# Attention scores from one product of the query and key weights, in a fused attention and mixture-of-experts kernel

### What does this kernel compute?

```python
xn = layernorm(x)                                  # x: (8, 512, 128)
Q, K, V = xn @ Wq + bq, xn @ Wk + bk, xn @ Wv + bv # 128 x 128 each
attn = softmax(Q @ K.T / sqrt(128)) @ V            # per batch, 512 x 512 scores
# 8 experts, the best 2 of each row, 176 hidden; and one shared expert, 352 hidden
out = x + attn + routed(xn) + sigmoid(xn @ w_s) * shared(xn)
```

### Which lines change?

With q = x Wq + bq and k = x Wk + bk, the score of a query row i and a key row s is, up to a term that is the same for all s, (x_i Wq Wk^T + bq Wk^T) x_s^T. The kernel forms Wq Wk^T once at the start (steps WT and WM), makes the queries with it, and uses the normalised rows themselves as keys. The term that depends on the query row alone shifts a whole row of scores; it is made as one more column of the values' product and added to the negated maximum. The scores become three products of halves, and the queries are kept in two halves. `ORDER` is replaced by another list of the same streams without the step K.

```diff
-        att += of("K Q" + " -AV -AA" * (b > 0) + " S0 S1 E0 E1 S2 S3 E2 E3 PI T0 T1 T2 T3", b)
+        att += of("Q" + " -AV -AA" * (b > 0) + " S0 S1 E0 E1 S2 S3 E2 E3 PI T0 T1 T2 T3", b)
...
 ORDER = """
-    M1 W1 M1 N1 M1 N1 M1 W1 X1 N1 M1 X1 F2 N1 F1 A2 X2 A1 F4 A2 F3 A1 F1 V1 A1 F3 A1 V1 F1 V1 F2 M1 H1
+    M2 N1 M1 N2 M1 V1 W1 X1 W1 N1 M1 W2 X1 A1 X1 F1 V1 F2 H3 M1 X1 H1 F4 A1 F3 N1 A1 F1 A1 V1 A3 F2 H1
...
+            def keep_turned_weights():
+                act.wait_ge(s_wt, 1)
+                nc.scalar.activation(hT[:, 0:2 * D], bank("WT", 0)[:, 0:2 * D], ACT.Copy).then_inc(s_wtk, 1)
+
+            def product_hi():
+                act.wait_ge(s_wm, 1)
+                nc.scalar.activation(wv_hi[:, VG - 1:VG], bank("WM", 0)[:, D + 3:D + 4], ACT.Copy, scale=SCALE)
+                nc.scalar.activation(wm_hi[:], bank("WM", 0)[:, 0:D], ACT.Copy, scale=SCALE).then_inc(s_wmhi, 1)
...
-            def keep_keys(b):
-                act.wait_ge(s_k, b + 1)
-                nc.scalar.activation(kT[:], bank("K", b), ACT.Identity, bias=bqk[:, 1:2]).then_inc(s_kk, 1)
...
+                nc.scalar.activation(qT_hi[:], bank("Q", b), ACT.Identity, bias=bqs[:]).then_inc(s_qhi, 1)
...
+            def product_lo():
+                made = bank("WM", 0)
+                dve.wait_ge(s_wmhi, 1)
+                nc.vector.scalar_tensor_tensor(out=wv_lo[:, VG - 1:VG], in0=made[:, D + 3:D + 4], scalar=SCALE,
+                                               in1=wv_hi[:, VG - 1:VG].bitcast(F32), op0=ALU.mult, op1=ALU.subtract)
+                nc.vector.tensor_scalar(bqs[:], made[:, D:D + 1], SCALE, None, ALU.mult)
+                nc.vector.tensor_scalar(rowc[:], made[:, D + 5:D + 6], SCALE, None, ALU.mult)
+                nc.vector.scalar_tensor_tensor(out=wm_lo[:], in0=made[:, 0:D], scalar=SCALE, in1=wm_hi[:].bitcast(F32),
+                                               op0=ALU.mult, op1=ALU.subtract).then_inc(s_wmlo, 1)
+
+            def queries_lo(b):
+                dve.wait_ge(s_qhi, b + 1)
+                nc.vector.scalar_tensor_tensor(out=qT_lo[:], in0=bank("Q", b), scalar=bqs[:], in1=qT_hi[:].bitcast(F32),
+                                               op0=ALU.add, op1=ALU.subtract).then_inc(s_qlo, 1)
...
             def row_max(b, j):
                 dve.wait_ge(s_sc, b * TJ + j + 1)
                 nc.vector.tensor_reduce(nmax[:, j:j + 1], bank(f"S{j}", b), AX.X, ALU.max, negate=True).then_inc(s_max, 1)
+                dve.wait_ge(s_max, b * TJ + j + 1)
+                dve.wait_ge(s_rowk, b + 1)
+
+                nc.vector.scalar_tensor_tensor(out=drop[:, j:j + 1], in0=nmax[:, j:j + 1], scalar=rowk[:, b, j:j + 1],
...
             def values(b, c):
                 r = b % RING
                 if b == 0:
-                    pe.wait_ge(s_wqlo, 1)
+                    pe.wait_ge(s_wvlo, 1)
+                    pe.wait_ge(s_wmlo, 1)
...
             def scores(b, j):
...
-                nc.tensor.matmul(bank(f"S{j}", b), qT[:, tile(b, j)], kT[:], start=True, stop=True).then_inc(s_sc, 1)
+                three(bank(f"S{j}", b), qT_hi[:, tile(b, j)], qT_lo[:, tile(b, j)], xT_hi[:, r], xT_lo[:, r]).then_inc(s_sc, 1)
...
-            def keys(b):
+            def turn_weights():
+                pe.wait_ge(s_front, 16)
+                wait_bank("WT", 0)
+                nc.tensor.transpose(bank("WT", 0)[:, 0:D], wq_raw[:, 0:D], ident)
+                nc.tensor.transpose(bank("WT", 0)[:, D:2 * D], wq_raw[:, D:2 * D], ident).then_inc(s_wt, 1)
+
+            def weights_product():
+
+                o = bank("WM", 0)
+                wait_bank("WM", 0)
+                pe.wait_ge(s_wtk, 1)
+                pe.wait_ge(s_bqc, 1)
+                nc.tensor.matmul(o[:, 0:D], wqT, wkT, start=True, stop=True, skip_group_check=True)
+                nc.tensor.matmul(o[:, D:D + 2], wkT, bqk, start=True, stop=True, skip_group_check=True)
+                nc.tensor.matmul(o[:, D + 2:D + 4], wqT, bqk, start=True, stop=True, skip_group_check=True)
+                nc.tensor.matmul(o[:, D + 4:D + 6], bq_cols, bqk, start=True, stop=True, skip_group_check=True).then_inc(s_wm, 1)
+
+            def queries(b):
                 r = b % RING
                 if b == 0:
-                    pe.wait_ge(s_wqlo, 1)
+                    pe.wait_ge(s_wmlo, 1)
                 pe.wait_ge(s_xlo, b + 1)
-                wait_bank("K", b)
-                three(bank("K", b), wq_hi[:, D:2 * D], wq_lo[:, D:2 * D], xT_hi[:, r], xT_lo[:, r]).then_inc(s_k, 1)
...
-                three(bank("Q", b), wq_hi[:, 0:D], wq_lo[:, 0:D], xT_hi[:, r], xT_lo[:, r]).then_inc(s_q, 1)
+                three(bank("Q", b), wm_hi[:], wm_lo[:], xT_hi[:, r], xT_lo[:, r]).then_inc(s_q, 1)
```

### Where does the old version spend its time?

How to read it: one execution, slowest core, us unless ns; L and a number is a source line. 1 busy time by engine, 2 the same in 40 slices (tenths; PEclk the granted TensorE clock), 3 DMA queues, 4 the chain that set the end, 5 groups by cost and what they waited for, 6 DMA issues and landing times.

```text
span 293.1 us, 5779 instructions
## 1 busy us (share of the span) xinstructions
PE 269.7 (92%) x1844; PEld 232.9 (79%) x1844; DVE 176.6 (60%) x526; ACT 175.3 (60%) x359; POOL 163.4 (56%) x174
## 2 busy tenths in 40 slices
PE   8799499999978999999999999999999999999980
PEld 8577399778847897989997898898997898897780
DVE  4789941967465564866434526454535457477996
ACT  2774887589379967197535844795429445432920
POOL 3670177777800476577777777876544364654500
PEclk9969899999999999999999999999999999999997
DMA  7989411111150121222221212336352224120392
GB/s 241 464 305 470 165 48 54 45 47 46 56 144 0 48 72 53 72 80 63 74 73 54 77 61 74 100 91 195 106 188 65 63 66 116 54 76 30 100 318 109
DMA packets 21406, 33.44 MB, mean 114 GB/s; under 512 B 3746, under 2 KB 14242, under 8 KB 21154
## 3 DMA queue, kind: packets, MB, share of 16 engines
q1 hardware_dynamic: 16770, 23.60, 24.4%
q0 software_dynamic: 4608, 9.48, 9.7%
HBM read 21.50 MB, written 16.85 MB: 131 GB/s over the span
## 4 chain that ended last, share of the span: by engine, by line
PE 58%; POOL 12%; ACT 11%; DVE 10%; issue 6%; DMA 1%; SPq 0%; DVEq 0%; ACTq 0%
POOL rows L435 11%; PE ps L1049 10%; PE ps L870 8%; PE ps L872 7%; PE ps L871 7%; PE ps L953 6%; PE ps L982 6%; PE ps L1035 5%; PE ps L944 3%; PE ps L1011 3%; DVE xs L789 3%; PE ps L959 3%; ACT xn L483 2%; ACT L556 1%; DMA frt<-in_front_dram 1%
## 5 line engine op out<-in xcount | busy, mean ns | idle before, releaser
L444 POOL DMA_INDIRECT res<-late x80 | 76.9, 961 | 69.5 <-ACT late L562 50.4
L435 POOL DMA_INDIRECT rows<-xn,idx x64 | 62.1, 971 | 22.6 <-issue 17.4
L807 DVE TENSOR_TENSOR hb<-late,ps 128x352 f32<-128x352 f32 x40 | 20.8, 521 | 51.4 <-ACT xgT_hi L549 30.9
L556 ACT ACTIVATE late<-ps 128x352 f32<-128x352 f32 x40 | 18.6, 464 | 46.5 <-PE ps L872 46.4
L1049 PEld LDWEIGHTS ps<-wrd,hT 128*128 128x128 f32 x320 | 40.2, 191 | 6.2 <-issue 5.4
L1049 PE MATMUL ps<-wrd,hT 128*128 x320 | 42.8, 276 | 0.2
L953 PE MATMUL ps<-kT,qT 128*128 128x512 f32 x64 | 32.1, 602 | 0.8 <-ACT late L562 0.5
L820 DVE COPY hT<-ps 128x384 f32<-128x384 f32 x40 | 22.1, 553 | 13.8 <-PE ps L1035 13.6
L562 ACT ACTIVATE late<-ps 128x256 f32<-128x256 f32 x40 | 15.4, 384 | 24.5 <-PE ps L1049 23.4
L982 PEld LDWEIGHTS ps<-v,pT 128*128 128x128 f32 x256 | 29.6, 192 | 0.3
L982 PE MATMUL ps<-v,pT 128*128 128x128 f32 x256 | 29.9, 275 | 0.0
(11 more groups left out here) (116 smaller groups left out, 560.6 us busy)
## 6 DMA issues: line engine op xcount, KB each, us to landing
rows<-in_blank_dram SPq DMA_DIRECT2D x2, 2580.0 KB, 19.3
late<-rows SPq DMA_DIRECT2D x40, 129.0 KB, 2.3
xn<-res SPq DMA_DIRECT2D x16, 256.0 KB, 3.8
xs<-in_x_dram SPq DMA_DIRECT2D x8, 256.0 KB, 5.1
wrd<-in_w_rd_dram SPq DMA_DIRECT2D x1, 2048.0 KB, 18.8
out_dram<-xs SPq DMA_DIRECT2D x8, 256.0 KB, 2.1
late<-in_w_ru_dram SPq DMA_DIRECT2D x2, 704.0 KB, 10.3
res<-late POOLq DMA_INDIRECT x80, 2.3
```

The costliest lines, as they stand in the source:

```text
L435: nc.gpsimd.indirect_dma_start(out=rows[g], out_offset=bass.IndirectOffsetOnAxis(ap=idx[:, w, n:n + 1], axis=0), in_=xn[:, b, j], in_offse ...
L444: nc.gpsimd.indirect_dma_start(out=res[g], out_offset=bass.IndirectOffsetOnAxis(ap=xg[:, p % XG_RING, k, D:DX].bitcast(U32), axis=0), in_= ...
```

### What were the times without the change?

| | before |
|---|---|
| median of 3 runs | 295.25 us (294.21 to 295.35) |
| profiled execution, its span | 294.9 us, 293.1 us |
| TensorE products, busy | 269.7 us (92%) |
| VectorE, busy | 176.6 us (60%) |
| ScalarE, busy | 175.3 us (60%) |
| GpSimd, busy | 163.4 us (56%) |
| mean granted TensorE clock | 0.977 of full |

### What was predicted before the run?

The prediction took TensorE's work to bound the kernel from 120 to 265 us. 295.25 us less 9.5 saved plus 2.5 charged for the later start gave 288.25, so 288.5 us, range 283.5 to 294.5.

### Faster or slower?

The kernel needs nearly the same time, 0.36% more.

The changed kernel takes 295.49 us (median of 20 runs, 293.93 to 297.06), the kernel before 294.53 us (20 runs): a ratio of 1.0036, 95% interval 1.0023 to 1.005. It is a little slower; a gain of 2.3% had been forecast.

The account below looks back on a forecast made before the run.

Parts of the forecast that it names:

- TensorE is busy for 143.33 of 145 us, so work taken off it is time taken off.: From 120 to 265 us: TensorE's work bounds the kernel, no other engine reaching 93 us, so removed work shortens the time.
- The size of the saving, 8.5 to 11.4 us, counted as 9.5.: TensorE: eight key projections removed, 6.3 us, and 32 score tiles made cheaper, 2.2 to 5.1 us.
- The lower price of 0.70 us for three products: Score tiles: three products of rounded halves, 512 columns, should cost 0.70 to 0.79 us like the query triple, against 0.86.
- First values 2 to 4 us later, charged at 2.5 us.: Kernel start: the weights' chain of some 4 to 5 us, partly hidden, delays first values and scatter; 2.5 us charged.
- The rival named beforehand,: Routed blocks: scatter 4 us later, too few other products left, saved work becomes idle TensorE; 298 us; chance of slower 0.10.

### Why was the prediction wrong?

**The main cause.** 288.5 us had been forecast and 295.49 us were measured. Two pieces of the kernel moved against each other, and both mainly through the new step list; the work taken off TensorE bought little. The first routed rows (rows sorted by expert, which TensorE turns in pairs of blocks) came 9.6 us later (83.18 to 92.78 us), and from the first of them to the last it took 8.7 us less (176.5 to 167.8 us). The change took 8.6 us of full-speed work off TensorE (264.9 to 256.3 us), and that work hardly sets the pace up to the last routed rows. When two of the three products of every score tile (128 queries by 512 keys) were left out as well, 64 products of 0.23 us or 14.7 us, the first routed rows came at 93.0 us, the stretch from first to last took 167.6 us, and the kernel 297.99 us, 1.0087 times the kernel before. 32 of these products, 7.4 us, stand in that stretch; 24 stand ahead of it, where the routed rows wait for GpSimd's row copies. In the piece behind it that kernel was 2.2 us longer, with TensorE's granted clock at 0.50 from 282 to 288 us (1.00 with all products).

**"TensorE is busy for 143.33 of 145 us, so work taken off it is time taken off."** This step failed. The step list packs other products into the waits of the routed pairs, and there a saved product leaves a hole. A pair with nothing beside it takes 3.29 us; a pair with a score tile of three products 3.16 us, and with one product 3.16 us as well. Where several tiles stood close together some time did come out, 1.8 us in three pairs, and 1.0 us was given back in the pairs behind: one pair went from 7.44 to 6.61 us and the next from 4.34 to 4.85. That the loop over TensorE, ScalarE and VectorE is what holds a pair at its 3.2 us is read from its rows; no run shortened one of its steps. GpSimd's copies are not what hides the saving either: with 40 copies of 1.26 us left out the kernel took 294.66 us, and with copies and products left out 294.78 us (167.2 and 166.6 us from first to last rows). The Trainium skill, page "Perfetto Trace Analysis", section Identifying the Most-Contended Engine, says that the busy share of matmuls does not show well how close TensorE is to its limit, and names the share of peak arithmetic and the busy share of weight loads instead. Here the weight loads were busy for 127.82 of the same 145 us, 88%, and that did not show that the saved work would bring so little.

**The size of the saving, 8.5 to 11.4 us, counted as 9.5.** Right in amount: score tiles 0.69 us apart instead of 0.86, eight key triples gone, 8.6 us in all. (The lower price of 0.70 us for three products stands in none of the rows it is said to come from; it came out right.) But it was counted in full, though the premise was read from 120 to 265 us, where only 16 of the 32 score tiles and four of the eight key triples of the kernel before stand. From first to last routed rows the new products take 4.0 us off TensorE in the new list (163.1 to 159.1 us, busy time times clock).

**"First values 2 to 4 us later, charged at 2.5 us."** The delay of the first values had another cause than the one priced, and what comes behind them was priced too low. TensorE's first products for the values came at 17.63 instead of 12.98 us, but the chain of the weights' product was done at 15.28 us; the new list puts the first queries, the turning of the next batch and the rounding of the values' own weights ahead of them. With the new products in the old list they came at 13.39 us, 0.4 us later than before, and with the old products in the new list at 18.59. The new list also puts shared-expert steps among the routing steps, and the first scatter (GpSimd's copies of the rows to memory by expert) started at 45.00 instead of 36.51 us; with these steps moved behind the routing steps, and the weights' steps moved ahead, it started at 41.90. The last of GpSimd's 32 row copies, most of them 1.26 us apart, began at 88.14 instead of 78.29 us, and the routed rows wait for it: 9.6 us, where 2.5 had been charged.

**Which part did what.** With the new list and the old products the routed rows started at 91.5 us and took 169.3 us (297.39 us in all): the list alone delays the rows by 8.3 us and speeds them by 7.2, with whole steps moved ahead of them (TensorE's work from first to last rows fell from 172.6 to 163.1 us, ScalarE's busy time from 107.5 to 93.1; which of them counted no run shows). With the new products in the old list they started at 88.7 us and took 174.9 us (301.23 us): the products alone cost 5.5 us ahead of the rows, save 1.6 us from first to last and lose 1.6 us behind the last. In the new list they save 1.5 us from first to last rows, of the 4.0 us that they take off TensorE there. Both savings are read from single profiles; with dummy products early in the old list the same stretch took 176.5 us, as before the change. What the added steps on VectorE cost (189.9 instead of 176.6 us busy) was not measured apart.

**The rival named beforehand,** a scatter 4 us later that turns the saved work into empty TensorE, at 298 us, was the nearer one: a scatter 8.5 us later, saved products that leave holes, 3.6 us more of empty TensorE. It missed that the new list does more work ahead of the routed rows, which gave 7.2 us back. That the kernel ended so near the one before is the sum of these two and not something the prediction or its rival foresaw: slower had a chance of 0.10, within 0.5% one of 0.07.

**The clock.** The kernel after lost 10.6 us of TensorE's busy time to the halved clock (1.2 of 2.4 GHz), the kernel before 4.8. That looks like the missing gain, but no run gave it back: with dummy products in the empty stretches the loss fell to 3.4 us and the kernel took 296.85 us. The dummies are work themselves, so this does not show that the clock costs nothing. The Trainium skill, page "TensorE: Matmul & The Clock Gate", section Terms, puts the penalty at about the time spent at the lower clock times one minus the clock's ratio. Estimated by it, a mean clock of 0.958 over 293.9 us costs 12.3 us, and 0.985 over 294.7 us costs 4.4; the kernel's time did not follow that difference.

**Still open.** How much an earlier end of the first scatter would give in the new list: moving the routing steps ahead brought its start to 41.90 us but its last copy only to 89.37 (88.14 in the kernel after), because GpSimd waited in between for a later batch's moments (296.11 us). And why the new products in the old list delay the first scatter by 5.3 us (36.51 to 41.81): with dummy products that keep the clock up it came at 39.35 us, and the other 2.8 us are not explained.

### What carries over to other kernels?

An engine that shows 99% busy between steps of a loop may only be filling that loop's waits: before pricing saved work, compare a loop step with filler and one without (here 3.16 and 3.29 us), and count only what exceeds the bare step. Count saved work only where it stands: half of the score tiles here stand outside the window that looked full. Price a change at the start by what waits for it in the end (here the routed rows, 9.6 us later), not by its own 2 or 3 us. When a change brings a new step list, time the list and the computation apart, for the two can cancel.

### What was not expected of the hardware?

The halved clock lasted long while TensorE had work. With the new products in the old list, TensorE stood empty for 1.58 us ahead of 21.30 us; the granted clock then was 0.50 from 23 to 43 us, with TensorE busy for 17.15 of these 20 us. Windows of that kernel (columns as in the windows above):

```profile
20.00:30.00 10.00, 8.70 (x39) 7.99 (x39) 7.99 (x28) 4.01 (x13) 0.43 (x1) 0.65 1.10 441
30.00:40.00 10.00, 7.15 (x35) 5.70 (x35) 7.71 (x35) 5.46 (x10) 1.02 (x1) 0.50 0.24 99
```

And filling waits was no safe remedy here: 64 dummy products in the kernel before moved the halved stretch from 13-20 us to 21-30 us, and the kernel went to 298.88 us.
